# Three sorted edge lists instead of two, and z rows by one-hot products

### Which function is being tuned?

```python
in_deg = jnp.minimum(jax.ops.segment_sum(ones, dst, num_segments=num_nodes), MAX_IN_DEGREE - 1)
out_deg = jnp.minimum(jax.ops.segment_sum(ones, src, num_segments=num_nodes), MAX_OUT_DEGREE - 1)
edge_proj = edge_attr @ W_sum + b_sum
sum3d = jax.ops.segment_sum(edge_proj, src, num_segments=num_nodes)
...
return x + z_in[in_deg] + z_out[out_deg] + cent_term + vor_term + sum3d
```

### What was edited?

There are three lists: columns 0 to 1100 are A, 1100 to 1450 are B, the rest C. A and B are read in windows of 640 rows and both are summed in the section of the scatter; C, in windows of 256 rows, in the section after it. The ranks come in chunks of 64, 192, 844, 350 and 113 columns, so there is one more sort on VectorE, with its counts on ScalarE. The ring of the scatter has units of 10 columns instead of 11. The z rows are no longer gathered: the degrees are spread over the partitions by a product, VectorE compares them with the row numbers, and TensorE multiplies the one-hots with the two tables, half of the tiles after the sums of A and half after those of B.

```diff
-W1 = 768
+W1 = 640
-CA = 1216
+WC = 256
+CA, CB = 1100, 1450
...
-        HC, RINGS = 11, 3
+        HC, RINGS = 10, 3
-        CHUNKS = ((0, 192), (192, CA), (CA, EC))
+        CHUNKS = ((0, 64), (64, 256), (256, CA), (CA, CB), (CB, EC))
...
+            sort_dve(dve, ch, src_c_tools, hi_src[:, CB:EC], WC, ECC, win1_b[:, NWAB:NW1], win1_s[:, NWAB:NW1], first_src_c,
+                     (src_c_sums, src_c_summed, 0), win1_base[:, NWAB:NW1])
+            rank_chunk(4, first_src_c)
...
+            def z_onehot(t):
+                dve.wait_ge(deg_spread, t + 1)
+                if t >= Z_HOTS:
+                    dve.wait_ge(z_made, t - Z_HOTS + 1)
+                dve.tensor_tensor(z_hot(t).rearrange("p (k n) -> p k n", k=4), ptr[:, t % 2, 0:2 * P].unsqueeze(1).to_broadcast([128, 4, 2 * P]),
+                                  deg_of[:].unsqueeze(2).to_broadcast([128, 4, 2 * P]), ALU.is_equal).then_inc(z_hot_ready, 1)
+            def add_z(t):
+                dve.wait_ge(z_made, t + 1)
+                dve.tensor_tensor(Rt(t), Rt(t), z_sum(t), ALU.add).then_inc(z_added, 1)
+            def z_tiles(t0, t1):
+                z_onehot(t0)
+                for t in range(t0, t1):
+                    if t + 1 < t1:
+                        z_onehot(t + 1)
+                    add_z(t)
+            sums(0, NWA)
+            z_tiles(0, Z_HALF)
+            sums(NWA, NWAB)
+            z_tiles(Z_HALF, NT)
...
+            def spread(t):
+                if t >= 2:
+                    pe.wait_ge(z_hot_ready, t - 1)
+                pe.matmul(ptr[:, t % 2, 0:2 * P], ident[0:NT, t:t + 1].to_broadcast([NT, 128]), deg_rows[:, 0:2 * P],
+                          start=True, stop=True).then_inc(deg_spread, 1)
+            def z_tiles(t0, t1):
+                spread(t0)
+                for t in range(t0, t1):
+                    if t + 1 < t1:
+                        spread(t + 1)
+                    pe.wait_ge(z_hot_ready, t + 1)
+                    if t >= 2:
+                        pe.wait_ge(z_added, t - 1)
+                    for which in range(2):
+                        for k in range(4):
+                            mm = pe.matmul(z_sum(t), z_hot(t)[:, (2 * k + which) * P:(2 * k + which + 1) * P], z_table(which, k),
+                                           start=(which == 0 and k == 0), stop=(which == 1 and k == 3))
+                    mm.then_inc(z_made, 1)
...
-            for t in range(NT):
-                gather_z(t)
...
-                if g >= Z_FROM and (g - Z_FROM) % 2 == 0 and turns < NT:
-                    add_z_out(turns)
-                    turns += 1
```

### What did one profiled run look like?

One profiled execution on the slowest core, in us unless ns is written; L12 is line 12 of the kernel. 1 busy time (PEld: TensorE's weight loads), 2 busy tenths in 40 slices (PEclk: granted clock), 3 DMA queues, 4 the chain that ended last, 5 costly groups with the idle time before them and its releaser, 6 DMA issues. The chain is left out here.

```text
span 7233.5 us, 55903 instructions
## 1 busy us (share of the span) xinstructions
PE 3673.4 (51%) x15976; PEld 2721.9 (38%) x15976; DVE 3400.7 (47%) x6509; ACT 751.5 (10%) x1759; POOL 3555.3 (49%) x3783
## 2 busy tenths in 40 slices
PE   0002111111112659599899656565555555555896
PEld 0000000000001226498688533333344343434785
DVE  9842222222224975788843445554533323337423
ACT  8100000000000043100032200000000000003232
POOL 2767777777775000002411466666666666640353
PEclk9999999999999999799999877777777777766998
DMA  4333333333332000288600333333333333352124
GB/s 109 98 92 95 91 95 95 95 92 95 95 95 60 0 2 1 89 298 285 217 1 2 100 91 91 90 91 91 92 91 92 92 93 93 92 72 90 47 72 153
DMA packets 594577, 675.30 MB, mean 93 GB/s; under 512 B 215966, under 2 KB 449496, under 8 KB 594034
## 3 DMA queue, kind: packets, MB, share of 16 engines
q0 software_dynamic: 145440, 364.03, 17.5%
q1 hardware_dynamic: 346606, 200.47, 10.0%
q10 hardware_dynamic: 102244, 107.43, 4.8%
HBM read 531.94 MB, written 139.66 MB: 93 GB/s over the span
## 5 line engine op out<-in xcount | busy, mean ns | idle before, releaser
L1704 POOL DMA_INDIRECT rows<-projected_rows,pw_in x1664 | 1600.4, 962 | 877.3 <-issue 458.0
L1953 PE MATMUL pg<-rows,hot 128*125 128x256 f32 x3328 | 1111.7, 486 | 1017.3 <-DVE hot L1793 767.0
L635 POOL DMA_INDIRECT rows_by_src_a<-ring,pos_src x1216 | 1186.7, 976 | 477.0 <-issue 469.2
L1953 PEld LDWEIGHTS pg<-rows,hot 128*125 128x125 f32 x3328 | 757.7, 240 | 1359.0 <-DVE hot L1793 889.3
L986 PE MATMUL pqkv<-hots 128*126 128x450 bf16 x1042 | 458.7, 595 | 1505.8 <-issue 1356.2
L1719 DVE TENSOR_TENSOR agg<-agg,pg 125x256 f32 x832 | 347.3, 417 | 1398.2 <-remote 1117.7
L986 PEld LDWEIGHTS pqkv<-hots 128*126 128x126 bf16 x1042 | 193.6, 217 | 1771.6 <-issue 1473.6
L661 DVE TENSOR_TENSOR hots<-pctx,src_low 128x1800 bf16<-128x1800 f32 x131 | 264.8, 2021 | 970.1 <-remote 609.3
L1135 POOL DMA_INDIRECT z_rows<-in_L_gnn_z_in,z_idx x50 | 70.8, 1415 | 1103.9 <-ACTq L1095 1062.4
L661 DVE TENSOR_TENSOR hots<-pctx,XT 128x1800 bf16<-128x1800 f32 x131 | 263.6, 2013 | 314.5 <-remote 223.1
L1793 DVE SCALAR_TENSOR_TENSOR hot<-pw_in,m_block_first,g_numbers 128x250 f32<-128x250 int32 x832 | 391.3, 471 | 32.4 <-issue 16.0
(11 more groups left out here) (442 smaller groups left out, 6127.6 us busy)
## 6 DMA issues: line engine op xcount, KB each, us to landing
ring<-in_edge_attr SPq DMA_DIRECT2D x142, 704.0 KB
XT<-rows_by_src_a ACTq DMA_DIRECT2D x252, 387.0 KB, 3.9
win<-rows_by_src_b SPq DMA_DIRECT2D x112, 387.0 KB
rows<-projected_rows,pw_in POOLq DMA_INDIRECT x1664
rows_by_src_a<-ring,pos_src POOLq DMA_INDIRECT x1216
XT<-moe_results SPq DMA_DIRECT2D x25, 448.0 KB
e_w<-in_L_ffn_W SPq DMA_DIRECT2D x16, 512.0 KB
pw_in<-pairs_by_dst SPq DMA_DIRECT2D x432, 2.0 KB
```

What stands on the lines that cost most here:

```text
L635: pool.indirect_dma_start(rows_a_d if c < CA else rows_b_d, bass.IndirectOffsetOnAxis(ap=pos_src[:, c:c + 1].bitcast(U32), axis=0), ring4[ ...
L1704: pool.indirect_dma_start(rows[:, (2 * (s % RU) + r) * D:(2 * (s % RU) + r + 1) * D], None, proj_d, bass.IndirectOffsetOnAxis(ap=pairs_of( ...
L1953: mm = pe.matmul(pg[0:P, s % 4, 0:D], hot[:, ((s % 4) * 2 + r) * P:((s % 4) * 2 + r + 1) * P], rows[:, (2 * (s % RU) + r) * D:(2 * (s % RU ...
```

### How long did it take before?

| what | value |
|---|---|
| median of three runs | 7239.4 us (7236.22 to 7239.58) |
| the profiled execution | 7235.3 us, span 7233.5 us |
| granted TensorE clock, mean | 0.888 |
| busy PE, DVE, ACT, POOL | 51%, 47%, 10%, 49% |
| first and last column of the scatter start at | 120.56 us, 2304.20 us |
| VectorE's share of 900 to 1400 us, beside the scatter | 128.50 us of 500 us |
| of 2400 to 2480 us, after it | 80.00 us of 80 us, 64 instructions |
| ranking of list B, 50 blocks | from 363.84 us to 540.99 us |
| VectorE: the two additions of z, 50 tiles | 20.9 us and 21.2 us |

### Did it help?

The kernel now needs 3.8% more time.

The kernel after took 7508.45 us (median of 8 runs, 7503.8 to 7514.59) against 7236.97 us for the kernel before beside it: ratio 1.0376, 95% interval 1.0364 to 1.0387. It is slower by 271.5 us. The profiled execution took 7512.64 us, its span is 7510.9 us (7233.5 before), the mean granted clock 0.891 (0.888 before).

What follows compares the result with a forecast made beforehand. The prediction took a chain of stages on VectorE and TensorE to bound the kernel where the change acts. It summed 7239 + 230 (sums and products) + 45 (late one-hots) = 7514 us, given as 7510 us, range 7430 to 7570.

Steps and rivals of the forecast that it cites:

- the z products: Between the sums on TensorE, overlapped with nothing: about 3.9 us a tile, 195 us for 50 tiles, and 15 us of starts.
- The other outcome that it named: VectorE's waits beside the scatter vanish, attention ends near 2000 us, sums run beside the scatter: near 6450 us; faster 0.06.
- The late start: Ahead of the degree one-hots, VectorE gets one more sort and ranked chunk: some 185 us, costing +45 us.
- the 185 us: VectorE's added sort and ranked chunk while the scatter runs, where a block took about 4 us.
- the 18 groups at 2.7 us of the prediction: Degree one-hot groups pushed past the scatter's end, costing 2.7 us each instead of hiding in its 10 us cadence: +45 us.
- The gain of the earlier scatter: The 64-column chunk starts the scatter about 20 us earlier, which units of 10 columns instead of 11 spend again.
- The sums: Window sums of lists A, B and C: 562 us against 542 us, no gain, because there are more windows.
- the main term: Stretch from the sums of A to the projection, with z products between sums: 772 us against 542, +230 us.

### Why was the prediction right, and which of its terms were mis-sized?

**The main cause: the z products stand alone on TensorE.** The prediction said that eight f32 matmuls of 256 columns and a spread per tile take 195 us and 15 us of starts, beside nothing else, and that only 42 us of additions are saved. The mechanism held. The products take 215.7 us in two stretches; in 107 us of the first, TensorE is busy for 106.13 us, VectorE for 40.28 us and DMA for 3% of the time. The two terms were mis-sized against each other: a tile took 4.26 us from one spread to the next (3396.61 to 3400.87 us) and not 3.9 us, 213 us for 50 tiles, and the starts took some 3 us and not 15 us. With the products alone put into the kernel before, it took 7412.32 us, 173.1 us more, 64% of the 271.5 us; with the gather put back into the changed kernel it took 7366.13 us, 142 us less than the changed one. In the kernel before, the gather shows no cost beyond its additions: without both, the sums of B fell from 194.7 to 152.7 us, by the 42 us of the additions. Beside the short sums of list C it was not free: they took 162.4 us with it and 84.7 us without.

**No list is summed beside the scatter, though the sums of A and B stand in its section of the program.** The scatter's last column goes out at 2293 us, and the sums start at 3088 us, behind the one-hots of the degrees, the statistics and the attention. The prediction read that from the kernel before (2304 and 3025 us) and expected the order to stay, which it did. The other outcome that it named, that VectorE's waits beside the scatter vanish and the sums do run beside it, did not come: a group of one-hots of the degrees still came every 10.0 us.

**The late start was right in kind and too small.** The prediction had VectorE starting the one-hots 185 us late, for one more sort and one more ranked chunk, and ending 45 us late. Measured were 292 us and 61 us, and the sums start 63 us late. The step that failed is the count of what VectorE does ahead of the one-hots: the change ranks five chunks where there were three, and the 185 us, for 50 blocks of about 4 us, leave nothing for the further sort. The smaller first chunk made the ranks of list B start 67 us late (423.3 against 356.4 us). The sort for list C took some 30 us more and its ranks 186 us, as much as the prediction gave to both. The lines of the ranks of B and C, with first and last start:

```profile
L721 DVE TENSOR_TENSOR_SCAN pqkv<-XT,first_src_b,ptr x50: 929/943/951, 423.3 to 613.1; 128x350 f32<-128x350 bf16 x50
L721 DVE TENSOR_TENSOR_SCAN pqkv<-XT,first_src_c,ptr x50: 454/460/549, 645.3 to 831.2; 128x118 f32<-128x118 bf16 x50
```

A third of the columns saved almost nothing here: 50 blocks of 350 columns took 190 us and 50 blocks of 118 columns 186 us, though VectorE was busy for only 40.73 of the 200 us from 660 to 860 us. The rate at which a late start turns into a late end was about right: beside the scatter a group takes 10.0 us, after it 2.53 us, so a quarter of the late start is paid; the 18 groups at 2.7 us of the prediction make 49 us rather than its 45 us. With the smaller first chunk alone the start was 80.8 us late, the end 14.6 us late and the time 13.6 us longer.

**The gain of the earlier scatter was partly lost, but not where the prediction had it.** It said that ring units of 10 columns would spend the 20 us won by starting after 64 columns. With windows of 640 rows and units of 10 columns alone the scatter ended at 2305.3 us against 2304.2 us: the units cost 1 us at most. In the changed kernel the scatter starts 25 us sooner (95.4 against 120.6 us) and ends 11 us sooner (2293.1 against 2304.2 us). It loses time in a stop: it has done its 64 columns, the ranks of the next 192 aren't there, and GpSimd waits 21.67 us.

```profile
198.80 0.97 POOL L663 DMA_INDIRECT rows_by_src_a<-ring,pos_src  x1 [21.67 <-DVE pos_src L746]
```

**The sums were cheaper than predicted.** The prediction gave a window of 640 rows 1.21 us, adding VectorE's two instructions and a gap, and the sums 562 us. The 270 windows of A took 303.1 us, 1.123 us each, and all sums 526.7 us. TensorE, busy for all of 299 us, sets this cadence: 10 matmul records of 0.112 us make 1.123 us, as 12 make 1.34 us in the kernel before. VectorE has 0.863 and 0.283 us to do, more than 1.123 us, and keeps up because in the records its next one-hot starts before the addition ahead of it has ended, at 3200.45 against 3200.52 us here.

```profile
3200.24 0.28 DVE L911 TENSOR_TENSOR XT<-XT,pqkv 128x125 f32 x1
...
3200.45 0.86 DVE L920 SCALAR_TENSOR_TENSOR hots<-XT,win_base,iota_f 128x625 f32<-128x625 f32 x1
```

Without z in either, three lists need 33.7 us more than two (303.1 + 138.9 + 84.7 against 340.3 + 152.7 us): windows of 640 rows with two lists save 8.3 us, and a third list with its own start and its 106 windows costs more.

**Why it still met 7508 us within 2 us.** The sums were forecast 35 us too long, the products and the step to list C 13 us too short, so the stretch from the sums of A to the projection grew by 207 us and not by 230 us. The late start was forecast 18 us too short, and 7 us came later in the kernel. The sum of the terms was 7514 us, given as 7510 us. The errors cancel; the closeness of the sum is partly luck, the sign and the main term are not.

### What carries over to other kernels?

Before turning a gather into products, look at what runs beside each: here a gather on an otherwise idle engine lay beside sums of 195 us, at the price of 42 us of additions, and 216 us of products on the engine that the sums keep busy had nothing to lie beside. The same gather and additions beside a shorter stage, of 85 us, nearly doubled it. Read from the timeline whether work that is to lie "beside" another really meets it in time; here the two were 800 us apart. When work moves out of the shadow of a slow stage, price it by both cadences, the one it leaves and the one it gets.

### What did the runs show of the hardware?

VectorE waits beside the scatter without a cause that the records name: 5 to 10 us ahead of almost every group of one-hots of the degrees, put down to "remote" or to issue, while GpSimd goes on at its own pace (0.97 us an issue and 0.30 us between two). The first four groups of the changed kernel are free of it, 2.53 us apart from 867.74 to 875.34 us beside the running scatter. The last wait, 5.80 us ahead of the group at 2299.63 us, lies almost wholly behind the scatter's last issue, which ran from 2293.05 to 2294.02 us. What makes the waits was not tested. The Trainium skill's "SBUF — State Buffer", section "SBUF: two separate sides", says that VectorE, in a 2-port mode or with two inputs in SBUF, and GpSimd take a shared pair of ports under an exclusive lock for a whole instruction; a wait of 7.88 us spans six issues of GpSimd, so the lock of a single instruction doesn't account for it here.

With the gather beside the sums of list C, TensorE was busy for 97 of 161 us and was granted 0.64 of its clock; a matmul's median was 417 ns, where it was 275 ns in the changed kernel's sums of C at a granted 0.94.

```profile
3539.00:3700.00 161.00, 97.04 (x424) 83.17 (x423) 102.71 (x309) 0.00 (x0) 94.14 (x97) 0.64 0.57 166
```

The Trainium skill's "TensorE: Matmul & The Clock Gate", section "What's actually happening", says that the gate's default is the lower of its two levels, 1.2 GHz, and that activity releases it to 2.4 GHz; the trace agrees in these stretches, at 0.64 where TensorE was busy for 97 of 161 us and 1.00 where it was full. It does not beside the scatter: from 900 to 2290 us of the changed kernel TensorE was busy for 240.01 of 1390 us, and the granted clock was 1.00 as well.

No engine was busy for more than 103 of those 161 us. GpSimd's 100 gathers start from 3534.5 to 3686.3 us, nearly the whole stage: 97.7 us of issues, 33.2 us of gaps between them, and 21.8 us of waits for VectorE's additions. The first two alone are 131 us, more than the 84.7 us of the stage without them, so GpSimd's own pace is a likely limit; it was not separated from the clock by a run.
